# Preparing a chunk of a routed feed-forward split into parts set between other tiles, with chunk 0's parts in the head stage's last step

**Profiler page.** One profiled execution on the slowest core, in us unless ns is written; L12 is line 12 of the kernel. 1 busy time (PEld: TensorE's weight loads), 2 busy tenths in 40 slices (PEclk: granted clock), 3 DMA queues, 4 the chain that ended last, 5 costly groups with the idle time before them and its releaser, 6 DMA issues. The chain is left out here.

```text
span 1748.6 us, 22023 instructions
## 1 busy us (share of the span) xinstructions
PE 1474.3 (84%) x7856; PEld 863.1 (49%) x7856; DVE 1121.7 (64%) x1692; ACT 872.2 (50%) x1588; POOL 357.6 (20%) x315
## 2 busy tenths in 40 slices
PE   7987948858999999999999987269898988989994
PEld 4554636622333333333333321258677777767784
DVE  3766525588888888888888881426545464564432
ACT  2444313306888888888888888130523315042230
POOL 1222920045120000000000000312424142341431
PEclk9999979958999999999999999579898999989997
DMA  6779693052443333333333310321222121311101
GB/s 202 246 249 323 216 183 121 32 94 67 80 80 56 56 56 56 56 56 56 56 56 56 56 50 19 104 66 50 53 82 50 48 62 37 78 31 39 38 7 19
DMA packets 106212, 145.84 MB, mean 83 GB/s; under 512 B 24048, under 2 KB 75136, under 8 KB 106112
## 3 DMA queue, kind: packets, MB, share of 16 engines
q1 hardware_dynamic: 89616, 111.85, 25.8%
q0 software_dynamic: 10640, 23.24, 6.4%
q10 hardware_dynamic: 5856, 9.44, 1.8%
HBM read 80.90 MB, written 63.06 MB: 82 GB/s over the span
## 5 line engine op out<-in xcount | busy, mean ns | idle before, releaser
L1127 DVE TENSOR_REDUCE h_halfmax<-h_sq 128x2 f32<-128x1024 f32 x512 | 601.2, 1219 | 76.9 <-PE h_sq L1029 76.9
L1097 ACT ACTIVATE h_p<-h_sk 128x512 f32<-128x512 f32 x988 | 538.4, 598 | 176.1 <-PE h_sk L1050 155.9
L1050 PE MATMUL h_sk<-h_q,h_k 50*128 50x512 f32 x988 | 246.4, 493 | 56.7 <-ACT h_p L1097 55.2
L1063 PE MATMUL h_po<-h_p,h_v 128*32 128x512 f32 x2048 | 273.6, 606 | 6.1 <-ACT h_p L1097 3.6
L1050 PEld LDWEIGHTS h_sk<-h_q,h_k 50*128 50x128 f32 x988 | 93.1, 184 | 335.2 <-ACT h_p L1097 322.6
L1029 PE MATMUL h_sq<-h_k,h_q 48*128 48x512 f32 x1024 | 196.0, 449 | 25.6 <-DVE h_halfmax L1127 14.2
L1507 PE MATMUL f_ob<-w_experts,f_h 128*128 x768 | 189.2, 408 | 0.0
L1507 PEld LDWEIGHTS f_ob<-w_experts,f_h 128*128 128x128 f32 x768 | 152.5, 200 | 32.8
L1359 POOL TENSOR_TENSOR f_h<-h_place,f_h 128x512 fp32r<-128x512 f32 x64 | 81.4, 1279 | 374.2 <-ACT f_h L1593 374.1
L1029 PEld LDWEIGHTS h_sq<-h_k,h_q 48*128 48x128 f32 x1024 | 100.6, 193 | 98.2 <-DVE h_halfmax L1127 78.2
L1584 ACT ACTIVATE f_x1p<-f_pair 128x1024 fp32r<-128x1024 f32 x8 | 8.2, 1024 | 272.2 <-PE f_pair L1462 272.2
(11 more groups left out here) (201 smaller groups left out, 1741.6 us busy)
## 6 DMA issues: line engine op xcount, KB each, us to landing
h_q<-q_d SPq DMA_DIRECT2D x84, 128.0 KB, 5.8
h_k<-k_d SPq DMA_DIRECT2D x84, 128.0 KB, 6.9
ot_d<-h_o ACTq DMA_DIRECT2D x32, 256.0 KB, 4.0
q_d<-t_parts SPq DMA_DIRECT2D x12, 512.0 KB, 5.0
k_d<-t_parts SPq DMA_DIRECT2D x12, 512.0 KB, 5.2
h_place<-xs_d SPq DMA_DIRECT2D x8, 530.0 KB, 3.8
p_xin<-in_L_attn_x SPq DMA_DIRECT2D x8, 512.0 KB, 5.2
xn_d<-p_xn SPq DMA_DIRECT2D x8, 512.0 KB, 3.7
```

The source lines that it names most:

```text
L1050: ins = nc.tensor.matmul(spread_banks[bank_at(f + g)], k6[r][at, p, j * P:(j + 1) * P], q6[r][at, p, c * CH:(c + 1) * CH], start=True, sto ...
L1063: ins = nc.tensor.matmul(po[h * VW:(h + 1) * VW, :], vh[n % RING][:, j, h, :], probs[u % PR][:, h, :], start=j == 0, stop=j == QT - 1)
L1097: nc.scalar.activation(probs[u % PR][:, h, :], spread_banks[bank_at(f)], ACT.Exp, scale=DH ** -0.5).then_inc(exp_done, 1)
L1127: nc.vector.tensor_reduce(halfmax[n % 2][:, m, :], sq[slot % 2][:, :, :], AX.X, ALU.max)\
```

**Old kernel.**

| | us |
|---|---|
| time, median of 3 (range) | 1748.11 (1744.59 to 1755.5) |
| the profiled execution: its own time, its span | 1750.29, 1748.6 |

**Reference program.**

```python
sa = softmax(q @ k.T / 4) @ v            # 16 heads of 16, per batch
x = _rmsnorm(src + sa @ Wo, norm1_w)     # out projection, norm
shared = _swiglu(flat @ W_shared_in) @ W_shared_out
g_probs = softmax(flat @ Wg_gate + group_bias)       # 2 groups
e_logits = flat @ We_gate + expert_bias              # 4 experts in each
p_expert = softmax(e_logits inside the chosen group) * g_prob
w = top-2 of p_expert, zero elsewhere
h = _swiglu(flat @ W1_shared)
routed = sum(h @ W2_experts[e] * w[:, e:e + 1] for e in range(8))
out = _rmsnorm(x + shared + routed, norm2_w)
```

**Change tried.** The preparation becomes a class `Routing` whose buffers and semaphores live through both the head stage and the feed-forward. `norm` is split in `squares` (now on VectorE), `root` (ScalarE) and `normalise`; `weigh` is split in `flag` and `weigh`; copying the transposed tokens goes from ScalarE to VectorE. Each part has a place of its own among the tiles. Chunk 0's parts stand in the head stage's last step, in PSUM that was two of the seven score banks of that step. The second weight of the shared part is loaded and split in the head stage. In the causal stage the batch after next is loaded from ScalarE's queue, two tiles later, and GpSimd's early loads for the head stage wait for those.

```diff
@@ causal_attention @@
+        BEHIND = 2
                 for n in range(HeadInputs.AHEAD):
+                    pool.wait_ge(loaded[n], CausalInputs.LOADS * 16 * (2 - (n == 0)))
                     heads.load(pool, n, heads_in)
...
                         sp.dma_start(ya_d[bass.ds((it * 2 + s) * S + i * P, P), :], ya[u % 2][:, :])\
                             .then_inc(ya_stored[u % 2], 16)
-                        if more and u % QT == QT - 1:
-                            inputs.load(sp, it * 2 + 2 + s, s, loaded[s])
...
             def _(act):
-                with act.Fori(0, B // 2) as it:
+                def load_next(b):
+                    for u in (b % 2 * QT + QT - 2, b % 2 * QT + QT - 1):
+                        act.wait_ge(ya_done[u % 2], (b // 2 - 1) * (U // 2) + u // 2 + 1)
+                    inputs.load(act, b, b % 2, loaded[b % 2])
+
+                for it in range(B // 2):
                     for u in range(U):
                         s, i = where(u)
+                        b = it * 2 + s + 1
+                        if u % QT == BEHIND and 2 <= b < B:
+                            load_next(b)
...
@@ class Routing (new; the parts that differ from the code before) @@
+    def squares(self, dve, c):
+        v, x1 = self.nc.vector, self.x1[:, :, 0:D]
+        own = self.chunk.saT[:, :, :].rearrange("p a b -> p (a b)").rearrange("p (j d) -> p j d", j=TPC)
+        self.link(dve, v.tensor_tensor(own, x1, x1, ALU.mult))
+        self.link(dve, v.tensor_reduce(self.ss, own, AX.X, ALU.add))
+        v.tensor_scalar(self.ms, self.ss, 1.0 / D, RMS_EPS, ALU.mult, ALU.add).then_inc(self.ms_done, 1)
+    def root(self, act, c):
+        act.wait_ge(self.ms_done, c + 1)
+        self.nc.scalar.activation(self.sd, self.ms, ACT.Sqrt).then_inc(self.sd_done, 1)
+    def take_turned(self, dve, c, fills):
+        key = ("XT", c)
+        dve.wait_ge(*fills.filled(key))
+        self.nc.vector.tensor_copy(self.chunk.saT[:, :, :], fills.buffer(key)[:, :, :]).then_inc(fills.free_of(key), 1)
+    def flag(self, dve, c):
+        dve.wait_ge(self.exped, c + 1)
...
@@ head_attention @@
-        spread_banks = [s[:, :] for s in sk] + [s[:, g, :] for s in sq for g in range(SIDES)]
+        spread_banks = [s[:, :] for s in sk] + [sq[0][:, g, :] for g in range(SIDES)]
...
+        ROOT_AT, TURN_AT, GATES_AT, EXP_AT, COUNT_AT = 8, 10, 11, 14, 15
...
+                pool.wait_ge(pv_done, (STEPS - AHEAD) * UNITS)
+                routing.constants(pool)
+                routing.send(pool, 0)
...
+                sp.wait_ge(routing.sa_done, Routing.SA)
+                chunk.load_values(sp, 1, routing.values_in)
+                sp.wait_ge(routing.sent, Routing.SENDS)
+                routing.load_sorted(sp, 0)
...
+                def first_way(w):
+                    if w == 1:
+                        pe.wait_ge(routing.const_set, Routing.CONSTS)
+                    if 1 <= w <= TPC:
+                        routing.out_projection(pe, 0, first, [w - 1])
+                    if w == TURN_AT:
+                        routing.turn_tokens(pe, 0, first)
+                    if w == GATES_AT:
+                        routing.gates(pe, 0, first)
+                    if w == COUNT_AT:
+                        routing.count(pe, 0, first)
...
                     if u:
                         mix(*divmod(u - 1, UNITS))
+                    if n == STEPS - 1:
+                        first_way(w)
...
+                    if f == LAST + ROOT_AT * GH:
+                        routing.root(act, 0)
+                    if f == LAST + EXP_AT * GH:
+                        routing.exponentials(act, 0)
...
-                nc.vector.reciprocal(chunk.tot[:, :, :], chunk.tot[:, :, :]).then_inc(inverted, 1)
-                dve.wait_ge(inverted, 1)
-                nc.vector.tensor_tensor(chunk.saT[:, :, :], chunk.val[:, :, :], chunk.tot[:, :, :], ALU.mult)\
-                    .then_inc(sa_made, 1)
+                for q in range(Routing.SA):
+                    routing.head(dve, 0, q)
+                routing.residual(dve, 0, first)
+                routing.squares(dve, 0)
+                routing.normalise(dve, 0)
+                routing.take_turned(dve, 0, first)
+                routing.route(dve, 0, first)
+                routing.flag(dve, 0)
+                routing.weigh(dve, 0)
+                routing.index(dve, 0, first)
+                for q in range(Routing.SA):
+                    routing.head(dve, 1, q)
@@ feed_forward: TensorE @@
-                out_projection(0)
-                turn_tokens(0)
-                gates(0)
-                count(0)
-                pe.wait_ge(wso_split, 1)
                 for c in range(NCH):
                     more = c + 1 < NCH
-                    turn_sorted(c)
                     if more:
-                        out_projection(c + 1)
+                        routing.out_projection(pe, c + 1, fills, range(TPC))
+                    if c == 0:
+                        turn_sorted(0)
...
-                    for f in range(4):
+                    for f in range(2 * KH):
                         hidden(c, f)
-                    if more:
-                        turn_tokens(c + 1)
-                    hidden(c, 4)
-                    if more:
-                        gates(c + 1)
-                    for f in range(5, 2 * KH):
-                        hidden(c, f)
+                        if f == TURN_AT and more:       # 5
+                            routing.turn_tokens(pe, c + 1, fills)
+                        if f == GATES_AT and more:      # 6
+                            routing.gates(pe, c + 1, fills)
...
                     for j in range(TPC):
                         shared(c, j)
+                        if j == 1 and more:
+                            turn_sorted(c + 1)
@@ feed_forward: ScalarE @@
-                        if f == 1 and more:
-                            squares(c + 1)
-                        if f == 3 and more:
-                            take_turned(c + 1)
-                        if f == 4 and more:
-                            exponentials(c + 1)
-                        if f == 5 and c:
-                            final(c - 1)
+                        if f == 0 and c:
+                            squares(c - 1)
+                        if f == ROOTS_AT:               # 2
+                            if more:
+                                routing.root(act, c + 1)
+                            if c:
+                                root(c - 1)
+                        if f == GATES_AT and more:
+                            routing.exponentials(act, c + 1)
@@ feed_forward: VectorE @@
                     for f in range(2 * KH):
                         gate_hidden(c, f)
-                        if f == 1 and more:
-                            normalise(c + 1)
-                        if f == 4 and more:
-                            route(c + 1)
-                        if f == 5 and c:
-                            final(c - 1)
-                        if f >= KH and c + 2 < NCH:
-                            head(c + 2, f - KH)
+                        if f == 0 and more:
+                            routing.squares(dve, c + 1)
+                        if f == 1 and c:
+                            mean_square(c - 1)
+                        if f == ROOTS_AT and more:
+                            routing.normalise(dve, c + 1)
+                        if f == ROOTS_AT + 1 and c:
+                            final(c - 1)
+                        if f == TURN_AT and more:
+                            routing.take_turned(dve, c + 1, fills)
+                        if f == GATES_AT and more:
+                            routing.route(dve, c + 1, fills)
+                            routing.flag(dve, c + 1)
                     if more:
-                        weigh(c + 1)
+                        routing.weigh(dve, c + 1)
                     for j in range(TPC):
                         sums(c, j)
...
+                        if c + 2 < NCH:
+                            routing.head(dve, c + 2, j)
...
```

More of the change, by code:

```diff
@@ L673, in _ @@
                 wait = Waits(sp, passed)
-                def turn(it, more):
+                inputs.load(sp, 1, 1, loaded[1])
+                with sp.Fori(0, B // 2) as it:
                     for u in range(U):
@@ L857, in load_xn, with __init__, buffer, free_of @@
             .then_inc(signal, 16)
-def head_attention(nc, inputs, ot_d, ffw, first_chunk):
+class Fills:
+    def __init__(self, buffers, made, free, keys):
+        self.buffers, self.made, self.free = buffers, made, free
+        self.n = {key: n for n, key in enumerate(keys)}
+    def buffer(self, key):
+        return self.buffers[self.n[key] % len(self.buffers)]
+    def free_of(self, key):
+        return self.free[self.n[key] % len(self.buffers)]
+    def emptied(self, key):
+        return self.free_of(key), self.n[key] // len(self.buffers)
```

(129 more changed lines are left out.)

595 lines of the change are left out of this document (300 added, 295 removed).

**Outcome.** The kernel now needs 5.7% less time.

| | us |
|---|---|
| before, median of 4 (range) | 1748.57 (1744.59 to 1755.5) |
| after, median of 4 (range) | 1648.95 (1645.77 to 1652.32) |
| ratio, 95% interval | 0.9427 (0.9391 to 0.9462) |
| the profiled execution after: its own time, its span | 1648.22, 1646.5 |

What follows compares the result with a forecast made beforehand. TensorE was taken to bound the steady chunks and ScalarE the head stage's last step. Savings of 35 us (chunk 0), 47 (steady chunks) and 15 (causal stage) sum to 97, giving 1651 us, 8 times in 10 between 1618 and 1692.

Steps and rivals of the forecast that it cites:

- steady chunks: Feed-forward chunks bound by TensorE: waits before count and transpose nearly all go, with some slow matmuls behind them; 47 us saved.
- chunk 0: Head stage's last matmul to first hidden tile: 63 us chain becomes about 28, mostly fitting under the last step; 35 us saved.
- causal stage: VectorE's 23.9 us wait for a store goes, ScalarE issues two loads, a few us each; 15 us saved.
- the clock: Steady chunks: matmuls at the lower clock behind each wait go with the waits, about 10 us in all.
- nearly all goes: Steady chunks: of TensorE's waits, 27.1 us before the count and 16.0 before the transpose, nearly all disappears.
- the two steps: Steady chunks: flags come two tiles earlier and the transpose one tile later, removing nearly all of 27.1 and 16.0 us.
- The growth: Head stage's last step: division by the sums, extra matmuls, table loads and lost banks lengthen it by 12 us.
- The remainder: Chunk 0 after the count: send, load, the stage's barrier, chunk 1's out projection and the split, about 16 us.
- the 29 us until the tokens were back: Chunk 0: the part of the 63 us dependent chain spent until the sorted tokens are back.
- The way to a slower kernel: ScalarE's issue blocks 18 us twice and last-step in-order waits stall scores and exponentials: about 1765 us; slower given 0.03.

Runs made afterwards that it cites:

- run 12: Not a label, but words of "In that run 12 matmuls": the kernel before with unused matmuls where TensorE waited, 1720.26 us.

**Why the prediction was right in its time and wrong in some of its terms.**

The main cause of the gain of 99.6 us (1748.57 to 1648.95) is that TensorE hardly waits any more in the steady chunks of the feed-forward, and so no longer runs slow behind its waits. From the first hidden tile of chunk 0 to that of chunk 7 it took 452.8 us instead of 517.7: 40.0 us less idle, 25.0 us less busy with the same work. About 3 us were given back in the last chunk. The forecast of 1651 us was met because errors of opposite sign cancelled, and that is luck: it put 47 us on the steady chunks, 35 on chunk 0 and 15 on the causal stage, and the traces show 61.7, 29.5 and 12.0, less 1.1 lost in the head stage.

*Steady chunks, the size.* The forecast took the two waits of 27.1 us (count, the matmul that needs the group flags) and 16.0 us (transpose of the next chunk's tokens) as nearly all gone, allowed about 10 us for matmuls at the lower clock behind them, and set about 1 us a chunk against that for new waits. The mis-sized term is the clock: 10 us, where TensorE's busy time fell by 25.0. Behind each wait the granted clock was 0.50 (the 1.2 GHz level) where the same place now shows 1.00: 72 expert matmuls took 18.4 to 19.5 us in five chunks and take 16.7, and 12 hidden matmuls took 3.9 to 5.5 us and take 3.1. The kernel before, with unused matmuls filling the time of its waits and no wait shortened, took 1720.26 us, 28.4 less than without them: that is what the low clock cost. In that run 12 matmuls took 3.01 us where idle time ahead of them had made it 5.49. The Trainium skill, on its page "TensorE: Matmul & The Clock Gate", in "Part 1: The HAM clock gate", says that the slower clock is the default state and that activity releases the faster one; the run with unused matmuls agrees.

*Steady chunks, the waits.* Of the wait at the transpose 9.1 of 16.0 us stayed, 1.67 us in five chunks, so "nearly all goes" was wrong for it. The wait is for a PSUM buffer that a gate tile of VectorE empties, and the final scaling of the chunk before, 3.9 us, now stands ahead of that tile. It no longer brings the clock down: the granted clock behind 1.67 us of idle time is 1.00, where it had been 0.50 behind one of 2.29 and, after 8 transposes, one of 0.8 us.

*Steady chunks, the reason.* The forecast said that the count no longer waits because the flags are computed two tiles earlier, and the transpose stands one tile later. It had the two steps exchanged: in the code the flags stand behind VectorE's seventh gate tile instead of its eighth, and the transpose behind the sixth hidden tile instead of the fourth. As a reason the flags' place failed too. With the flags put back behind the last gate tile (1652.81 us) the count did not wait, and the stretch from the first hidden tile to the end took 534.0 us against 533.9. With the four divisions by the attention's sums set ahead of those flags as well, about 9 us of VectorE, the count waited 37.5 us in six chunks, the clock behind it was 0.50, and the kernel took 1702.1 us. So in the changed kernel late flags do no harm as long as the divisions stand behind them, among the expert tiles, and 49.3 us of harm when they stand in front. That the divisions made the flags late in the kernel before as well is argued from its trace, where they and the final scaling stand in an unbroken row ahead of the flags. Whether early flags alone would have been enough, with the divisions left ahead of them, and what the place of the final scaling is worth, was not tried.

*Chunk 0.* The forecast said that most of the chain between the head stage and the first hidden tile fits under the last step, that this step grows by 12 us, and that 16 us remain behind the count. The growth was right: 42.3 to 53.4 us, 11.1. The remainder was mis-sized: from the end of the head stage to the first hidden tile it takes 23.6 us. TensorE stands 10.9 us at the stage's barrier, up to which VectorE divides chunk 1's values, and 5.3 us more for a PSUM buffer, 1.6 of them because the residual that empties it waits for an input. And hiding is not where most of the gain comes from. With the parts of chunk 0 on TensorE and ScalarE set behind the last unit the kernel was only 12.6 us slower (1661.55 us), since the step then took 42.4 us again. With the sorted tokens loaded behind the other transfers it was 20.7 us slower (1669.63 us). The forecast counted the 29 us until the tokens were back as part of one chain and did not see that they were mostly the place of one load in SyncE's list.

*Causal stage.* The wait of 23.9 us for the store went as forecast, and ScalarE's two pauses for issuing the loads, 9.6 us together, are near the 9 that the forecast's 15 us leave for them. The mis-sized term is the wait: VectorE's 23.9 us had cost TensorE 21.95, and the two pauses cost it 5.3 and 4.6 us, which leaves about 12 us. With the causal stage as before the kernel took 1660.73 us, 11.8 more.

*The way to a slower kernel.* The forecast named 1765 us for the case that ScalarE's issue of a load blocks for 18 us twice, without adding that time up from terms. The issue did not block so: the longest one took 3.8 us, with GpSimd's loads held back behind it. Whether it is that holding back which kept it short was not tried.

**What to carry to other kernels.**

A wait of the engine that bounds a stage is priced with what runs behind it: read the granted clock of the first microseconds after the wait, and compare the duration of the same matmuls elsewhere. To find why an engine's result is late, list what stands ahead of it on its own engine before giving it another place: here, once the divisions had been moved, the place of the flags was worth nothing, and the divisions put in front of them cost 49.3 us. Where a chain ends in a transfer, look first at what stands ahead of it in the list of the engine that issues it: here that place was worth 20.7 us, and hiding the chain under other work 12.6 us, since the work that hid it grew by 11.1.

**What the runs showed of the hardware that had not been expected.**

Added work on a waiting TensorE made the kernel faster: 163 unused matmuls took 28.4 us off (1748.63 to 1720.26 us), because the useful matmuls behind them ran at a granted clock of 1.00 instead of 0.50. And the length of an idle time alone did not decide the clock behind it: in the kernel before, 2.29 us and then 0.8 us, with eight transposes between, were followed by 0.50, while a single one of 2.50 us ahead of the last chunk's hidden tiles left it at 1.00, as one of 1.67 us ahead of eight transposes did in the changed kernel. What does decide it, no run here separates.
